# A decoder layer on eight cores: the first chunk's cross stage by feature halves, with copies, weight sums and TensorE fillers in another order

**Profiler page.** One profiled execution on the slowest core, in us unless ns is written; L12 is line 12 of the kernel. 1 busy time (PEld: TensorE's weight loads), 2 busy tenths in 40 slices (PEclk: granted clock), 3 DMA queues, 4 the chain that ended last, 5 costly groups with the idle time before them and its releaser, 6 DMA issues.

```text
span 166.9 us, 5729 instructions; the slowest of 8 cores (164.5 to 166.9 us)
## 1 busy us (share of the span) xinstructions
PE 152.2 (91%) x2250; PEld 120.0 (72%) x2250; DVE 126.1 (76%) x530; ACT 83.1 (50%) x301; POOL 57.2 (34%) x143
## 2 busy tenths in 40 slices
PE   0469956999999999999999999999999999999983
PEld 0358636688788979877999898768985676656641
DVE  5679674799888589999986989896765457774593
ACT  3556094566477676766434754233361433133641
POOL 4452290421454649853072763230204100000300
PEclk9999999999999999999999999999999999999999
DMA  3989981000000000000000000000000010000000
GB/s 47 266 268 344 338 289 60 0 6 0 4 0 6 0 4 0 6 4 0 4 2 4 0 4 4 31 4 2 4 0 4 2 35 4 0 6 0 31 0 31
DMA packets 3338, 7.57 MB, mean 45 GB/s; under 512 B 496, under 2 KB 1648, under 8 KB 2928
## 3 DMA queue, kind: packets, MB, share of 16 engines
q1 hardware_dynamic: 3312, 7.22, 14.2%
HBM read 6.69 MB, written 0.52 MB: 43 GB/s over the span
## 4 chain that ended last, share of the span: by engine, by line
PE 77%; DMA 8%; ACT 4%; SPq 4%; DVE 4%; issue 2%; ACTq 0%
PE ps_rec L1212 23%; PE ps_rec L1233 16%; PE ps_rec L1238 10%; PE ps_a L1291 9%; DMA w_in<-in_gate 8%; PE ps_rec L1348 4%; PE ps_x L1251 4%; PE ps_gu L1398 3%; SPq L422 3%; PE ps_f L1257 2%; PE ps_x L1257 2%; PE ps_x L1438 1%; ACT w_abs L719 1%; DVE amh L1113 1%; PE ps_gu L1407 1%
## 5 line engine op out<-in xcount | busy, mean ns | idle before, releaser
L1212 PE MATMUL ps_rec<-warm 128*128 128x376 f16 (+2 forms) x238 | 65.4, 348 | 0.0
L615 ACT ACTIVATE ps_ring<-ps_rec 128x8 f32<-128x8 f32 x127 | 20.6, 162 | 59.1 <-PE ps_rec L1238 57.0
L1233 PEld LDWEIGHTS ps_rec<-gs_hi,a_hi 128*128 128x128 f16 x508 | 31.7, 96 | 17.4 <-DVE gs_hi L829 13.9
L1233 PE MATMUL ps_rec<-gs_hi,a_hi 128*128 128x4 f16 x508 | 42.8, 169 | 0.1
L1233 PE MATMUL ps_rec<-gs_hi,a_lo 128*128 128x4 f16 x508 | 41.4, 167 | 0.0
L829 DVE SCALAR_TENSOR_TENSOR gs_hi<-tau,ps_ring 128x8 f16<-128x8 f32 x127 | 21.2, 167 | 19.1 <-ACT ps_ring L615 17.1
L1233 PEld LDWEIGHTS ps_rec<-gs_hi,a_lo 128*128 128x128 f16 x508 | 32.8, 97 | 0.0
L1238 PE MATMUL ps_rec<-gs_lo,a_hi 128*128 128x4 f16 x508 | 32.7, 169 | 0.0
L833 DVE TENSOR_TENSOR_SCAN gs_lo<-ps_ring,gs_hi 128x24 f16<-128x24 f32 x127 | 26.3, 207 | 4.3
L1212 PEld LDWEIGHTS ps_rec<-warm 128*128 128x128 f16 x238 | 20.4, 97 | 7.8 <-issue 0.4
L1238 PEld LDWEIGHTS ps_rec<-gs_lo,a_hi 128*128 128x128 f16 x508 | 21.3, 97 | 0.0
(11 more groups left out here) (216 smaller groups left out, 277.1 us busy)
## 6 DMA issues: line engine op xcount, KB each, us to landing
w_in<-in_gate SPq DMA_DIRECT2D x1, 1024.0 KB, 12.9
w_in<-in_up SPq DMA_DIRECT2D x1, 1024.0 KB, 16.0
w_in<-in_down SPq DMA_DIRECT2D x1, 1024.0 KB, 17.7
xin<-in_x SPq DMA_DIRECT2D x4, 128.0 KB, 11.2
cin<-in_ctx SPq DMA_DIRECT2D x1, 512.0 KB, 10.0
out<-ot SPq DMA_DIRECT2D x4, 128.0 KB, 1.7
wk<-in_wk SPq DMA_DIRECT2D x1, 256.0 KB, 5.2
wv<-in_wv SPq DMA_DIRECT2D x1, 256.0 KB, 5.4
```

The source lines that it names most:

```text
L615: act.activation(state, halves(ps_rec[s.p], s)[:, :, k * B:(k + 1) * B], ACT.Tanh, scale=1.0 / PRE_SCALE).then_inc(s_state, 1)
L1212: pe.matmul(spare[:, 0:w], warm[:, 0:P], warm[:, 0:w], start=not add, stop=True, skip_group_check=add)
L1233: pe.matmul(out(m), w[:, k2, m * P:(m + 1) * P], gs_hi[q][:, :, k2, 2], start=False, stop=False, skip_group_check=True)
```

**Old kernel.**

- three runs: 167.58 us median (166.57 to 169.53)
- profiled execution, its own time: 168.69 us
- its span, slowest core (core 7): 166.9 us
- spans of cores 0 to 6: 164.5 to 165.0 us
- granted TensorE clock, mean by core: 0.998 to 1.000
- busy PE / DVE / ACT / POOL: 152.2 / 126.1 / 83.1 / 57.2 us
- start of the loop to its end, core 7: about 29.5 to 152 us

**Reference program.**

```python
x = x + wkv_attention(layernorm(x))          # k, v, r projections, scan over time, W_output
q = layernorm(x)
for t in range(128):                         # per batch row
    r = decay * r + ctx[t] * ctx[t]
    inp = (q[t] * r) @ Wi.T + bi
    gate = sigmoid(inp @ Wg.T + bg)
    state = tanh((gate * state + (1 - gate) * inp) @ A.T + inp @ Bm.T)
    x[t] = x[t] + state @ Wo.T + bo
# ternary weights: round(w / mean|w|) clipped to -1..1; activations rounded to 8 bits
x = x + down(silu(gate(layernorm(x))) * up(layernorm(x)))
```

**Modification.** In the first chunk the transposes of the second norm, `retained`, `inp`, `gate`, `gated_inp` and `preactivation` are signalled and waited for by feature half, each half in a bank of its own, with the matmuls in the order of their input half. The eight weight sums of the gate matrix become five ahead of the `inp` copies, one between them and the gate copies, and two in the loop, which moves later sums, totals and scales by one to two steps. `mix_weights_now` and the second `square_ctx` go behind the gate copies, `recurrence_weights` part 0 ahead of `stats2`. Fillers: eight in place of six ahead of the first chunk's transposes, none in place of two and one behind them, and five in place of seven ahead of the last chunk's `xq_T`. The ring is filled up to eight steps ahead once.

```diff
-SUM_AT = [0, 1, 2, 7, 8, 9, 10, 11, 12, 13, 14]
+SUM_AT = [0, 1, 2, 7, 8, 9, 10, 11, 12, 13, 14, 15, 16]
-FILL_AHEAD = [1, 2, 4, 2] + [1, 2, 1, 2] * 3
+FILL_AHEAD = [1, 2, 8, 2] + [1, 2, 1, 2] * 3
-SUM_START = pieces(0)
-SUM_SCALAR = pieces(1, part=slice(0, 4)) + pieces(2, part=slice(0, 7))
+SUM_START = pieces(0, part=slice(0, 6))
+SUM_SCALAR = pieces(0, part=slice(6, 8)) + pieces(1, part=slice(0, 4)) + pieces(2, part=slice(0, 7))
...
+            def evac_inp_half(h):
+                act.wait_ge(pe_inp, h + 1)
+                act.activation(inp[FIRST.p][:, h, 0:FIRST.n], inp_bank(h), ACT.Identity, bias=cols[:, 5, h:h + 1])\
+                    .then_inc(s_inp, 1)
+            def evac_gate_half(h):
+                act.wait_ge(pe_gate, h + 1)
+                act.activation(tau[FIRST.p][:, h, 0:FIRST.n], gate_bank(h), ACT.Tanh, bias=bgh[:, h:h + 1], scale=0.5)\
+                    .then_inc(s_tau, 1)
...
-            ] + [(weight_sum, *mj) for mj in SUM_START] + [
-                (evac_k, SECOND), (mix_weights_now, 1), (evac_inp, FIRST), (square_ctx, SECOND), (evac_gate, FIRST),
+            ] + [(weight_sum, *mj) for mj in SUM_START[:5]] + [
+                (evac_inp_half, 0), (evac_inp_half, 1), (weight_sum, *SUM_START[5]), (evac_gate_half, 0), (evac_gate_half, 1),
+                (square_ctx, SECOND), (mix_weights_now, 1),
...
-                (stats2, FIRST), (first_residual_bias,), (norm2, dve, FIRST), (retained, FIRST), (recurrence_weights, 0),
-                (recurrence_weights, 1), (recurrence_weights, 2), (recurrence_weights, 3), (gated_inp, dve, FIRST),
+                (quotient, dve, FIRST), (retention, FIRST), (recurrence_weights, 0), (stats2, FIRST),
+                (first_residual_bias,), (norm2, dve, FIRST), (retained_half, 0), (retained_half, 1),
+                (recurrence_weights, 1), (recurrence_weights, 2), (gated_half, 0), (gated_half, 1),
+                (recurrence_weights, 3),
...
-                (8, weight_totals, 0, 2), (15, weight_scales, 0, 2),
-                (16, weight_totals, 2, 3), (19, weight_scales, 2, 3)]
+                (10, weight_totals, 0, 2), (15, weight_scales, 0, 2),
+                (17, weight_totals, 2, 3), (19, weight_scales, 2, 3)]
...
+            def from_half(bank, w, src, k, done):
+                for m in range(H):
+                    last = pe.matmul(bank(m), w[:, k, m * P:(m + 1) * P], src[FIRST.p][:, k, 0:FIRST.n], start=(k == 0),
+                                     stop=(k == H - 1))
+                    if k == H - 1:
+                        last.then_inc(done, 1)
+            def inp_from(k):
+                pe.wait_ge(ld_w["wi"], 16)
+                pe.wait_ge(s_ret, k + 1)
+                from_half(inp_bank, wi, ret, k, pe_inp)
...
-                (keep_warm, 6 * WARM_N), (norm2_T, FIRST), (keep_warm, 2 * WARM_N), (inp_mm, FIRST, 0),
-                (inp_mm, FIRST, 1), (keep_warm, WARM_N), (gate_mm, FIRST, 0), (gate_mm, FIRST, 1),
-                (preactivation, FIRST, 0, 0), (preactivation, FIRST, 0, 1),
-                (preactivation, FIRST, 1, 0), (preactivation, FIRST, 1, 1),
+                (keep_warm, 8 * WARM_N), (norm2_T, FIRST), (inp_from, 0), (inp_from, 1), (gate_from, 0), (gate_from, 1),
+                (first_preactivation, False, 0), (first_preactivation, False, 1), (first_preactivation, True, 0),
+                (first_preactivation, True, 1),
...
-                (down, CHUNKS[-2], 1), (keep_warm, 7 * WARM_N, ps_rec[0]), (xq_T, LAST),
+                (down, CHUNKS[-2], 1), (keep_warm, 5 * WARM_N, ps_rec[0]), (xq_T, LAST),
```

More of the change, by code:

```diff
@@ L71 @@
 CLIP_AT = [19, 20, 21, 21, 23, 23, 24, 25, 27, 28, 30, 31, 32, 38, 39, 44, 47, 47, 55, 56, 57, 57, 58, 58]
-TERNARY_AT = [20, 21, 22, 23, 24, 25, 26, 27, 29, 30, 32, 33, 37, 39, 41, 45, 50, 51, 56, 57, 58, 59, 60, 61]
+TERNARY_AT = [20, 21, 22, 23, 24, 25, 26, 27, 29, 30, 32, 33, 37, 39, 40, 45, 50, 51, 56, 57, 58, 59, 60, 61]
 WARM_N = 512
@@ L340, in xq_bank, with by_half, kept_bank, inp_bank @@
             return ps_rec[LAST.p] if s is LAST else ps_f
+        def by_half(s):
+            return s.c + H
+        def kept_bank(h):
+            return (ps_x, ps_f)[h][:, 0:FIRST.n]
+        def inp_bank(m):
+            return (ps_x, ps_gu[1])[m][:, 0:FIRST.n]
+        def gate_bank(m):
+            return (ps_f, ps_gu[0])[m][:, 0:FIRST.n]
         def quarter(t, q):
@@ L401, in gated_inp @@
         def gated_inp(eng, s):
-            wait(eng, s_tau, s.c + 1)
+            wait(eng, s_tau, by_half(s))
             w = slice(0, s.n)
@@ L697, in exp_bonus @@
                 last.then_inc(s_exp, 1)
+            def evac_inp_half(h):
[6 more added lines that the diff above has]
+                    .then_inc(s_tau, 1)
             def evac_inp(s):
-                wait(act, pe_inp, s.c + 1)
+                wait(act, pe_inp, by_half(s))
                 for h in range(H):
@@ L706, in evac_gate @@
             def evac_gate(s):
-                wait(act, pe_gate, s.c + 1)
+                wait(act, pe_gate, by_half(s))
                 for h in range(H):
@@ L791, in _ @@
                 (exp_key, FIRST), (exp_decay, FIRST), (exp_bonus, FIRST), (evac_v, FIRST), (evac_norm, SECOND),
-                (denominator, FIRST), (evac_r, FIRST), (one_more, FIRST), (square_ctx, FIRST),
-            ] + [(weight_sum, *mj) for mj in SUM_START] + [
-                (evac_k, SECOND), (mix_weights_now, 1), (evac_inp, FIRST), (square_ctx, SECOND), (evac_gate, FIRST),
+                (denominator, FIRST), (evac_r, FIRST), (one_more, FIRST), (square_ctx, FIRST), (evac_k, SECOND),
+            ] + [(weight_sum, *mj) for mj in SUM_START[:5]] + [
+                (evac_inp_half, 0), (evac_inp_half, 1), (weight_sum, *SUM_START[5]), (evac_gate_half, 0), (evac_gate_half, 1),
+                (square_ctx, SECOND), (mix_weights_now, 1),
             ], pre=[
@@ L798, in _ @@
             ], post=[
-                (9, quantise_x), (11, evac_xq), (15, silu_tanh, 0), (18, silu_tanh, 1), (19, silu_tanh, 2),
+                (9, quantise_x), (11, evac_xq), (15, silu_tanh, 0), (17, silu_tanh, 1), (19, silu_tanh, 2),
                 (26, silu_tanh, 3),
@@ L844, in fill @@
                     dve.wait_ge(s_ring, 1)
-                wait(dve, s_tau, s.c + 1)
+                wait(dve, s_tau, by_half(s))
                 dve.tensor_scalar(triples(g, GROUP)[:, :, :, 1].rearrange("p b h -> p h b"),
@@ L1036, in first_residual_bias, with retained_half, gated_half @@
                 dve.tensor_tensor(x2bo[0:FIRST.n, FIRST.c], ps_x[0:FIRST.n, 0:D], bo[0:FIRST.n], ALU.add).then_inc(s_x2bo, 1)
+            def retained_half(h):
+                s = FIRST
+                dve.wait_ge(pe_xn2T, h + 1)
+                dve.wait_ge(s_retr, 1)
+                dve.tensor_tensor(tokens(ret[s.p], s)[:, h], kept_bank(h).rearrange("p (t b) -> p t b", b=B),
+                                  rseg[s.set][:, h, :, 1:s.seg].rearrange("p b t -> p t b"), ALU.mult).then_inc(s_ret, 1)
+            def gated_half(h):
+                dve.wait_ge(s_tau, h + 1)
+                w = slice(0, FIRST.n)
+                dve.tensor_tensor(ginp[FIRST.p][:, h, w], tau[FIRST.p][:, h, w], inp[FIRST.p][:, h, w], ALU.mult)\
+                    .then_inc(s_ginp, 1)
             def retained(s):
-                wait(dve, pe_xn2T, s.c + 1)
+                wait(dve, pe_xn2T, by_half(s))
                 wait(dve, s_retr, s.c + 1)
@@ L1168, in _ @@
                 (weighted, dve, FIRST), (scan_p, FIRST), (bonus_p, FIRST), (reciprocal, FIRST, 0),
-                (quotient, dve, FIRST), (retention, FIRST),
-                (stats2, FIRST), (first_residual_bias,), (norm2, dve, FIRST), (retained, FIRST), (recurrence_weights, 0),
-                (recurrence_weights, 1), (recurrence_weights, 2), (recurrence_weights, 3), (gated_inp, dve, FIRST),
+                (quotient, dve, FIRST), (retention, FIRST), (recurrence_weights, 0), (stats2, FIRST),
+                (first_residual_bias,), (norm2, dve, FIRST), (retained_half, 0), (retained_half, 1),
+                (recurrence_weights, 1), (recurrence_weights, 2), (gated_half, 0), (gated_half, 1),
+                (recurrence_weights, 3),
                 (fill, 0),
@@ L1301, in att_out @@
                     if s.c:
-                        wait(pe, s_tau, s.c)
+                        wait(pe, s_tau, by_half(CHUNKS[s.c - 1]))
                     wait(pe, s_out, s.c - 2)
@@ L1315, in norm2_T, with gate_from, first_preactivation @@
                 if s is FIRST:
+                    for h in range(H):
+                        pe.transpose(kept_bank(h), xn2[s.p][0:s.n, h * P:(h + 1) * P], ident[0:s.n, 0:s.n])\
+                            .then_inc(pe_xn2T, 1)
+                    return
+                if s is FIRST:
                     pe.wait_ge(s_x2bo, 1)
                 transposes(ps_x, xn2[s.p], s).then_inc(pe_xn2T, 1)
+            def from_half(bank, w, src, k, done):
```

(35 more changed lines are left out.)

**Predicted.** Step 0's start, bound by ScalarE on the slowest core, and the tail set the time. Gains of 2.2 + 0.4 = 2.6 us on core 7 and 1.6 elsewhere, taken as 2.2, gave 165.4 us, range 163.9 to 166.9.

**Outcome.** Run time went down by 1.4%.

| | before | after |
|---|---|---|
| median | 167.48 us (166.57 to 169.53, 4 runs) | 164.82 us (164.71 to 165.04, 4 runs) |
| ratio | | 0.9863 (95% interval 0.9839 to 0.9886) |
| profiled execution: own time, slowest span | 168.69, 166.9 us | 164.78, 163.0 us |
| spans of the eight cores there | 164.5 to 165.0, one of 166.9 | 162.4 to 163.0 |
| median core span | 164.8 us (200 spans, 25 later runs) | 162.8 us (32 spans) |

The account below looks back on a forecast made before the run.

Parts of the forecast that it names:

- 1.4 us for the others: Ahead of the loop, cores other than core 7: gate matrix landed about 2 us earlier, ScalarE delayed less; gain 1.4 us.
- 2.2 us for a late core: First chunk on core 7: with halves the gated matmuls end at 27.3 instead of 29.50, a gain of 2.2 us.
- Ahead of the loop the slowest core is bound by ScalarE: Before the loop on core 7: sums and copies delay the `inp` copy to 25.28, though its matmuls ended at 24.41.
- The tail: Behind the loop: five fillers instead of seven end at about 156.07, not 156.50; 0.4 us less, all on the path.
- The loop's steps follow each other at a fixed pace that the change does not touch: In the loop: step pace unchanged, so only step 0's start and the tail's length count; no loop time gained or lost.
- The 0.2 us for the moved recurrence weights: Ahead of the statistics, cores other than core 7: part 0 (0.88) exceeds 0.66 us of idle time, giving 0.2 back.
- The sum: Whole kernel: gain of 2.6 us on core 7 and 1.6 on the others; 2.2 taken as the likeliest case.
- The way to the other side: Loop start: three fillers gone, clock falls, matmuls slow twofold for some steps, about 171.5 us; slower by over 2%: 0.03.

Follow-up runs that it names:

- two small parts put back: Changed kernel with seven fillers for five ahead of the last transposes and the first chunk's second hidden tanh behind step 18, not 17: 166.51 us, ratio 0.9894.

**Why the prediction was right.**

The forecast was 165.4 us with a range of 163.9 to 166.9; measured were 164.82 us, from 167.48, ratio 0.9863 (0.9839 to 0.9886).

**Main cause: the first chunk's stages by feature halves.** The prediction worked out that with halves the gated matmuls would end 2.2 us earlier on the slowest core, and gave 1.4 us for the others without its working. From the first chunk's transposes to the end of those matmuls the profiled kernel before took 6.62 to 6.82 us on seven cores and 7.44 on core 7, the changed one 5.25 to 5.26 on all eight: 1.37 us less on a usual core. Of the 1.37 us, 0.57 are gained up to the `inp` copies, 0.26 from them to the gate matmuls and 0.54 behind those, so the gain comes from overlap at each hand-over. With all of ScalarE's order put back, the halves alone still had 5.26 us on the two cores where ScalarE was free in time, and with the three fillers between the stages put back as well 5.27 on four. The weight pieces that VectorE does elsewhere have no part in it: before as after, `gated_inp` found VectorE idle (0.88 us of waiting for ScalarE's tanh on core 0 before).

The prediction's 2.2 us for a late core was not seen itself, as no core of the changed kernel was late. It forecast 5.24 us from the transposes to the end on such a core and 5.26 was measured on the others, but partly by luck: the gate matmuls were put 2.04 us behind the start of the transposes and stood 2.34 behind it, and what followed took 2.92 us in place of 3.2.

**ScalarE's order is worth nothing alone.** The prediction opened with "Ahead of the loop the slowest core is bound by ScalarE". That was true of that one core and not of the kernel: on the seven others the `inp` copies started 0.04 to 0.25 us after their matmuls. The kernel before with the order alone changed took 167.78 us, ratio 1.0002 (0.9968 to 1.0036). The late core of the profiled execution owed its 2 us partly to waiting for ScalarE (0.8 us more than the others from the transposes on) and for the larger part to arriving late at the transposes, at 22.06 where the others had 20.35 to 20.97. The Trainium skill, "TensorE: Matmul & The Clock Gate", section "Architectural detail: the array is 16× 32×32, not 1× 128×128", says that ScalarE's queue is strictly first in, first out. The trace agrees: on core 7 of before this weight copy, whose result is needed only in the loop, ran ahead of the `inp` copies although their input had been ready since 24.41.

```profile
24.48 0.90 ACT L622 ACTIVATE w_now<-wv,cols 128x256 f32<-128x256 f32 x2
```

**Beside the halves the order matters.** The halves want ScalarE 0.57 us earlier. With the halves and without the order the kernel took 166.87 us, only 0.6 less than before (ratio 0.9932 against 0.9863 with both). Its median core span was 163.3 us, 0.5 above the changed kernel's, but its slowest span was 165.05, 2.0 above, because single cores ran at a lower mean clock. So every core gains from the halves, but the metric, which is the slowest core, got most of the gain only with both. How much of that is the order is not firm: in four executions each on another chip the kernel with both but two small parts put back took 166.51 us, and the one with the halves, the old order and the fillers back 166.62. The order also matters when the gate matrix lands late: 4.27 us lay between a late landing and the copies in the old order, 2.01 lie there in the new one.

**The tail: right.** 0.4 us was forecast from five in place of seven fillers ahead of the last chunk's transposes, and from the first filler to those transposes it went from 1.51 to 1.08 us.

**"The loop's steps follow each other at a fixed pace that the change does not touch": this step failed.** A one-step move of a hidden tanh in the first chunk's list, which the shortened diff does not show, put it into step 49, beside a rounding of 0.59 us and a copy of 0.38; that step took 1.18 us, and 0.97 with the tanh back one step later. Over the loop 0.13 us of the tail's 0.43 was given back.

**The 0.2 us for the moved recurrence weights: failed too.** The prediction took their 0.88 us from where they stood before and set them against 0.66 of idle time. In the new place they took 0.66 on core 0. The statistics started 0.11 us after the attention matmuls ended, where it was 0.04 before, and the statistics-to-transposes time stayed at 2.18 us: at most 0.07 was lost.

**The sum.** The median core span fell from 164.8 to 162.8 us: 1.37 + 0.43 - 0.13 = 1.67 us of it is shown. The other 0.3 is an earlier arrival at the transposes in the changed kernel's traced execution; the kernels with ScalarE's order put back, or with only two small parts put back, arrived 0.3 to 0.4 us later in theirs, so it is not credited to the change, and it stays open. The rest of the 2.66 us is stragglers and time outside the spans: the slowest span was 0.6 us above the median core before and 0.3 after, and an execution's own time exceeded its slowest span by 1.8 to 2.9 us before and by 1.8 in every execution of the changed kernel, for which no run here shows the reason. Part of this may be luck of four executions: with only two small parts of the change put back, two of four executions had a core over 1 us behind the others, and in the traced one it was late before it came to anything that the change touches.

The prediction took 2.2 us as a mix of 2.6 on a late core and 1.6 on the others. The 1.6 came out as 1.67, with some luck: the 0.2 us that was taken off for the weights was hardly lost, and the 0.13 us that the loop did lose had been put at nothing. What lies above the 1.67 is only partly explained.

**The way to the other side.** The prediction feared a falling clock once three fillers were gone, at a price of about 6 us. In the changed kernel the clock stayed at 0.996 or more on all 32 cores. With the halves, ScalarE's old order and the same few fillers 11 of 80 cores fell to 0.99 or less, with spans 1.2 to 3.9 us above the median core. In two traced cores, one with a late gate matrix and one with the old order and the fillers back, TensorE waited 2.96 us for ScalarE; the granted clock then fell to 0.56 in the one and to 0.50, the lower level of 1.2 GHz, in the other, as means over 2 us, and the gate matmuls took 2.04 to 2.05 us in place of 1.13. The same page of the Trainium skill, Part 1, section "What's actually happening", says that an idle TensorE drops to half rate and that activity releases it. The trace agrees: with the late gate matrix the granted clock was 0.59 and 0.56 in the two stretches of 2 us behind the idle time, and 1.00 again in the next, with TensorE busy throughout. The danger was real, and the changed kernel has almost no wait there that could set it off.

Fillers alone are no safe guard: with the gate matrix late, 15 of 32 cores fell in the kernel before, which has all of them, and 11 of 80 in the changed kernel, which has not. With the matrix in time, the old order and the halves, it was 11 of 80 without the fillers and 1 of 32 with them, too few executions to say what they are worth.

**What to carry to other kernels.**

Read the waits of a stage on every core before calling an engine its bound: here the slowest core waited 0.87 us for ScalarE, seven others 0.04 to 0.25, and the order that removes that wait changed nothing alone, while handing over by halves took 1.37 us off a usual core. Order work for a distant consumer behind copies that a chain waits for even where it costs nothing on a typical core, as it decides what a late transfer costs (4.27 or 2.01 us here) and, it seems, whether TensorE idles long enough to lose its clock: with the halves and the old order the slowest core was 2.0 us longer than with both, on record from ten and four executions. When a list of placed work is shifted by a step, check what else that engine has in the new step: one tanh in a full step cost 0.21 us.

**What the runs showed of the hardware that was not expected.**

- The same VectorE operation, `ab` from two 128x512 operands, took 0.88 us where it stood before, beside GpSimd multiplies, and 0.65 to 0.66 us in its new place with GpSimd idle or nearly so. That GpSimd is the reason was not tried.
- With half a matrix (0.5 MB) loaded ahead of the gate matrix its landing spread widely over the cores: 18.9 to 21.5 us in the kernel before, where seven cores had 18.1 to 19.0, and 19.3 to 21.8 in the changed one, where all had 17.6 to 18.1. An added transfer is a poor way to set an exact delay.
- Execution time outside the slowest core's span varied from 1.8 to 2.9 us in the kernel before and from 1.8 to 2.8 in the one with ScalarE's order alone, and was 1.8 in the changed kernel's four executions, but 1.8 to 2.4 with two small parts of it put back. The cause is not known.
